# Scores of the large heads over three PSUM banks in place of two, the general ring over five in place of six

## What was changed

The eight banks are split 3 and 5 in place of 2 and 6. Pair p writes its two heads into banks 2p mod 3 and (2p+1) mod 3, so that consecutive pairs share one bank. The exponentials now signal after each head, the head in the shared bank first, and the scores of pair p wait for the first head of pair p-1 only. The order of the steps on every engine is as before; where the two banks are 2 and 0, ScalarE takes head 1 before head 0.

```diff
--- before.py
+++ after.py
@@ -47,6 +47,7 @@
 NQK, NROPE, NV, NPR, NPT, NO = 3, 2, 3, 2, 2, 12
 NPX = 8
 NVA = 3
+NXS = 3
 NLN = 4
 
 ATT = [(0, 0), (0, 1), (0, 2), (0, 3), (1, 0), (0, 4), (1, 1), (0, 5), (1, 2), (0, 6), (0, 7), (1, 3),
@@ -540,8 +541,7 @@
         ysc = part_of(hostP, P, 0, [2, CC * D])
 
         banks = ctx.enter_context(nc.psum_tensor("banks", [P, 8, 512], F32))
-        xs = banks[:, 0:2, :]
-        G = ring("general", banks[:, 2:8, :], 6)
+        G = ring("general", banks[:, NXS:8, :], 8 - NXS)
 
         s_first = signal("first_weights_loaded", 16)
         s_values = signal("value_weights_loaded", 16)
@@ -582,6 +582,11 @@
         def pair_of(g):
             L, b = ATT[g // NC]
             return L, b, g % NC
+
+        def score_banks(p):
+
+            a, b = 2 * p % NXS, (2 * p + 1) % NXS
+            return banks[:, min(a, b):max(a, b) + 1:abs(a - b), :], (0, 1) if a < b else (1, 0)
 
         def rope_of(g):
 
@@ -896,11 +901,12 @@
                 act.wait_ge(*s_dv.at(("max", p)))
                 if p >= NPR:
                     act.wait_ge(*G.filled(("t", p - NPR, 1)))
-                for r in range(2):
+                xs, order = score_banks(p)
+                for r in order:
                     for t, (lo, hi) in enumerate(((0, P), (P, 3 * P))):
                         ins = a.activation(probs[:, p % NPR, r, lo:hi], xs[:, r, lo:hi], ACT.Exp,
                                            bias=nmax[:, p % 2, t, r:r + 1], accum_out=sums[:, p % 2, t, r:r + 1])
-                ins.then_inc(*s_ac.inc(("exp", p)))
+                    ins.then_inc(*s_ac.inc(("exp", p, order.index(r))))
 
             def turned_copy(p, r):
                 key = ("t", p, r)
@@ -1066,12 +1072,13 @@
 
             def maxima(p):
                 dve.wait_ge(*s_sc.at(p))
+                xs = score_banks(p)[0]
                 v.tensor_reduce(nmax[:, p % 2, 0], xs[:, :, 0:P], AX.X, ALU.max, negate=True)
                 v.tensor_reduce(nmax[:, p % 2, 1], xs[:, :, P:3 * P], AX.X, ALU.max, negate=True)\
                     .then_inc(*s_dv.inc(("max", p)))
 
             def reciprocals(p):
-                dve.wait_ge(*s_ac.at(("exp", p)))
+                dve.wait_ge(*s_ac.at(("exp", p, 1)))
                 v.reciprocal(rsum[:, p % 2], sums[:, p % 2]).then_inc(*s_dv.inc(("rsum", p)))
 
             def turned_copy(p, r):
@@ -1456,7 +1463,8 @@
             def score(p):
                 L, b, c = pair_of(p)
                 if p:
-                    pe.wait_ge(*s_ac.at(("exp", p - 1)))
+                    pe.wait_ge(*s_ac.at(("exp", p - 1, 0)))
+                xs = score_banks(p)[0]
                 for r in range(2):
                     masked(xs[:, r, 0:P], mask, first=True)
                     masked(xs[:, r, 2 * P:3 * P], mask)
```

## The computation

```python
def _L0_attn_ref(x, wq, wk, wv, wo):
    ...
    q, k, v = (proj(wq), proj(wk), proj(wv))
    scores = jnp.einsum('bhqd,bhkd->bhqk', q, k) * scale
    causal = jnp.tril(jnp.ones((S, S), dtype=bool))
    scores = jnp.where(causal, scores, -jnp.inf)
    probs = jax.nn.softmax(scores, axis=-1)
    out = jnp.einsum('bhqk,bhkd->bhqd', probs, v)
    out = out.transpose(0, 2, 1, 3).reshape(B, S, N_HEADS * HEAD_DIM)
    return jnp.einsum('bse,he->bsh', out, wo)
...
    x = _layernorm(x + _L0_attn_ref(x, ...), axis=-1)
    x = _layernorm(x + _L0_xattn_ref(x, ctx_512, ...), axis=-1)
    x = _layernorm(x + _L0_ffn_ref(x, ...), axis=-1)
    x = _layernorm(x + _L1_attn_ref(x, ...), axis=-1)
    x = _layernorm(x + _L1_xattn_ref(x, ctx_512, ...), axis=-1)
    x = _layernorm(x + _L1_ffn_ref(x, ...), axis=-1)
    return x
```

## Where the time went without the edit

| | us |
|---|---|
| median of 3 runs | 1337.56 |
| lowest, highest | 1335.82, 1346.32 |
| the profiled execution's own time | 1341.51 |
| its span in the profile | 1339.7 |
| TensorE busy | 1145.6 (86%) |
| VectorE busy | 858.1 (64%) |
| ScalarE busy | 734.5 (55%) |
| GpSimd busy | 567.5 (42%) |

### Profiler output for the unedited kernel

How to read it: one execution, slowest core, us unless ns; L and a number is a source line. 1 busy time by engine, 2 the same in 40 slices (tenths; PEclk the granted TensorE clock), 3 DMA queues, 4 the chain that set the end, 5 groups by cost and what they waited for, 6 DMA issues and landing times.

```text
span 1339.7 us, 28492 instructions
## 1 busy us (share of the span) xinstructions
PE 1145.6 (86%) x9850; PEld 839.9 (63%) x9850; DVE 858.1 (64%) x2481; ACT 734.5 (55%) x2210; POOL 567.5 (42%) x636
## 2 busy tenths in 40 slices
PE   6789999899998989999998899998999987762870
PEld 4567677576776666766776666766666665431650
DVE  4457567577677867775775777787778786442004
ACT  3545656466575665666656556665665664432320
POOL 4332332354334632463225456555546554123352
PEclk9999999699999999998999999999999999665995
DMA  9321201221112211221002222222212222301113
GB/s 254 96 79 28 80 20 32 58 78 53 33 59 55 69 41 33 77 61 60 20 2 86 53 56 72 70 55 66 77 47 74 51 81 88 103 11 47 37 49 97
DMA packets 75757, 84.05 MB, mean 63 GB/s; under 512 B 13589, under 2 KB 56772, under 8 KB 75616
## 3 DMA queue, kind: packets, MB, share of 16 engines
q1 hardware_dynamic: 71216, 73.90, 19.4%
q0 software_dynamic: 3104, 7.97, 2.0%
q10 hardware_dynamic: 1296, 0.36, 0.1%
HBM read 46.37 MB, written 18.94 MB: 49 GB/s over the span
## 4 chain that ended last, share of the span: by engine, by line
PE 57%; DVE 14%; ACT 10%; issue 9%; POOL 5%; DMA 3%; SPq 1%; POOLq 0%; ACTq 0%; DVEq 0%
PE banks L1442 7%; PE banks L1492 7%; ACT hostX L901 7%; PE banks L1593 5%; PE banks L1472 4%; PE banks L1426 4%; PE banks L1506 4%; PE banks L1469 4%; PE banks L1579 3%; PE banks L1552 2%; PE banks L1623 2%; PE banks L1481 2%; DVE nm L1158 2%; PE banks L1785 2%; PE banks L1452 2%
## 5 line engine op out<-in xcount | busy, mean ns | idle before, releaser
L780 POOL TENSOR_TENSOR hostX<-hostX,rsum 128x256 f32<-128x256 f32 (+1 forms) x256 | 206.7, 829 | 317.0 <-DVE rsum L1075 315.1
L989 ACT ACTIVATE hostP<-banks 128x512 f32<-128x512 f32 (+1 forms) x384 | 217.0, 572 | 105.1 <-PE banks L1579 70.6
L901 ACT ACTIVATE hostX<-banks,nmax 128x128 f32<-128x128 f32 (+1 forms) x512 | 208.2, 429 | 0.0
L1158 DVE TENSOR_REDUCE nm<-banks 128x2 f32<-128x512 f32 x256 | 173.5, 682 | 47.3 <-PE banks L1552 46.0
L1481 PE MATMUL banks<-ident,hostX 128*128 128x128 f32 x768 | 118.9, 275 | 5.5 <-DVE nm L1158 4.5
L1593 PE MATMUL banks<-hostP,va 128*32 128x256 f32 (+1 forms) x1536 | 105.3, 395 | 15.6 <-ACT hostP L989 14.5
L1492 PE MATMUL banks<-hostX 128*64 128x256 f32 (+1 forms) x1024 | 116.1, 349 | 2.3 <-DVE hostX L1082 1.8
L1579 PE MATMUL banks<-hostS 75*128 75x256 bf16 x512 | 104.0, 293 | 8.7 <-DMA hostS<-nmp 5.0
L901 ACT ACTIVATION_READ_ACCUMULATOR hostX<-banks,nmax 128x1 f32 x512 | 110.7, 216 | 0.0
L1426 PE MATMUL banks<-mask,identb 128*128 128x128 bf16 x768 | 86.1, 225 | 27.0 <-ACT hostX L901 25.9
L1492 PEld LDWEIGHTS banks<-hostX 128*64 128x64 f32 x1024 | 64.5, 140 | 66.9 <-issue 49.2
(11 more groups left out here) (290 smaller groups left out, 2529.8 us busy)
## 6 DMA issues: line engine op xcount, KB each, us to landing
hostX<-hostX SPq DMA_DIRECT2D x256, 64.0 KB, 2.0
hostS<-parts_d SPq DMA_DIRECT2D x48, 288.0 KB
hostS<-parts_d SPq DMA_DIRECT2D x144, 96.0 KB
parts_d<-part SPq DMA_DIRECT2D x48, 192.0 KB, 2.3
hostX<-in_m_w SPq DMA_DIRECT2D x16, 256.0 KB, 6.1
slots_d<-hostP POOLq DMA_DIRECT2D x1, 2080.0 KB, 15.6
hostS<-slots_d SPq DMA_DIRECT2D x8, 260.0 KB, 2.8
sums_d<-hostP POOLq DMA_DIRECT2D x1, 2048.0 KB, 14.6
```

The source lines that it names most:

```text
L780: ins = g.tensor_tensor(out=here, in0=here, op=ALU.mult, in1=rsum[:, p % 2, t].unsqueeze(2).to_broadcast([P, 2, hi - lo]))
L901: ins = a.activation(probs[:, p % NPR, r, lo:hi], xs[:, r, lo:hi], ACT.Exp, bias=nmax[:, p % 2, t, r:r + 1], accum_out=sums[:, p % 2, t, r ...
L989: a.activation(px[:, m % NPX, 0:width], G.bank(key)[:, 0:width], ACT.Exp)\
L1158: ins = v.tensor_reduce(nm[:, n % 2, :, h], s.rearrange("p (t n) -> p t n", t=2), AX.X, ALU.max, negate=True)
```

## A guess before measuring

The prediction took TensorE to bound the kernel while the large attention runs. From 1337.6 us it subtracted 12 us for earlier scores and added 5 us for the smaller ring: about 1331 us, 8 times in 10 between 1315 and 1354.

## Timing with the edit

Run time went up by 0.82%.

The kernel with the change took 1347.12 us (median of 20 runs, 1343.1 to 1353.93), the one before 1336.55 us (median of 20, 1325.93 to 1346.32). The ratio is 1.0082, 95% interval 1.0064 to 1.0101: slower by 0.8%, where 0.5% faster was forecast. In a second comparison, in other rounds (the last experiment), the ratio was 1.0022, interval 1.0000 to 1.0044. One of the 17 executions of the kernel before in that comparison took 5922.8 us and is left out of its ratio. So the change costs between nothing and one per cent; it never gained.

A forecast was written before the change was run, and what follows sets the result against it.

The forecast's parts named there:

- That TensorE bounds the kernel, and that only the few per cent that it idles can move: Large attention, 500 to 700 us: TensorE is busy 189.6 of 200 us, so the change touches only its idle time.
- That the wait at the scores loses 20 us: Mask matmul heading the scores: of 25.9 us waiting for the previous pair's exponentials, in 34 waits, 20 us go.
- That 60% of it, 12 us, reaches the end: Whole kernel: of the 20 us removed at the scores, 12 us shorten the run; TensorE meets its feeding engines sooner.
- That a ring of five costs 5 us: General ring: waits of 4.5 us (turns) and 2.3 us (small heads' scores) rise by 7 us, 5 us after hiding.
- The way to the slower side: ScalarE holds ring banks behind a pair's four exponentials, 2.6 us, which five banks no longer bridge: about 1358 us.
- The 32 us: Slower case: each second of the 128 pairs stalls TensorE 0.5 us more, adding 32 us.

The follow-up runs named there:

- the last experiment: The whole change and the change with scores waiting for both heads, run in the same rounds on another chip: 1344.23 and 1355.17 us, kernel before 1342.36 us.

## Looking back

### Why the prediction was wrong

The forecast was 1331 us: 20 us of waiting at the scores removed, 12 us of that reaching the end, 5 us added by the smaller ring. The kernel took 1347.12 us for 1336.55 us, ratio 1.0082 (1.0064 to 1.0101): inside the stated range of 1315 to 1354 us, but slower where faster was forecast. The main cause is the bank taken from the general ring. With that bank removed alone, and everything else as before, the kernel took 1353.32 us for 1337.03 us, ratio 1.0117 (1.0074 to 1.0159). In another comparison, five ring banks with the three rotating score banks but without the earlier scores cost 0.8%, about 11 us. The earlier scores give back 5 to 11 us of these 11 to 16 us, and what is left is the loss.

- **That TensorE bounds the kernel, and that only the few per cent that it idles can move.** The first is right: it was busy 189.6 of 200 us from 500 to 700 us before and 189.3 after, and the exponentials and their accumulator reads took 428 and 216 ns for 429 and 216 ns. The second bounds a gain only. Stalls also went into busy time: with five ring banks alone the span grew by 17.4 us, 6.7 us of it busy time with the same matmuls.
- **That the wait at the scores loses 20 us.** Right: TensorE's wait for the exponentials went from 25.9 to 6.3 us. About 3 us of that come with the smaller ring, as the wait was 22.7 us with five ring banks alone.
- **That 60% of it, 12 us, reaches the end.** Somewhat high: it is 5 to 11 us. The changed kernel with the scores waiting for both heads differs in this wait alone. It was 5.3 us slower than the change where the two were measured apart (1352.4 for 1347.1 us) and 10.9 us by the medians where they ran in the same rounds (1355.17 for 1344.23 us; 7.8 us by the ratios). The rest met other waits. A part of these is seen: the turns idled 0.7 to 2.2 us longer than with the whole wait, and TensorE waited 3.7 us for the turned probabilities of ScalarE, a wait that was 0.4 us before and with the whole wait. Where the remainder goes was not isolated.
- **That a ring of five costs 5 us.** This is the step that failed, by a factor of two to three: it costs 11 to 16 us (1.0117; 1.0112 and 1.0080 with the rotation added). The forecast took two wait rows that named a ring reader, 4.5 us ahead of the turns and 2.3 us ahead of the small heads' scores, and let them double. Those two rows hardly changed (3.6 and 2.5 us after). To let the waiting double was about right; what was doubled was too small. Counted by bank from the semaphore events, 76 starts were bound by the ring before and 137 after, 30 us and 61 us of excess. The two rows hold 7 of the 30 us. They miss the rest for two reasons. First, the ring's waits are scattered: whoever reads a bank late holds up whichever result comes five places later. The small heads' values waited 5.9 us for VectorE's row maxima instead of 0.5 us; most other waits that appeared hold 1.4 us or less each, under a dozen pairs of lines. Second, many are shorter than a matmul's own passage and are booked as busy. With a ring of four the same 9850 matmuls showed 34.5 us more busy time at the same clock, as much again as the 35.4 us more of idle time. The forecast also gave each reader a fifth less time before its bank is needed again; the median from release to reuse fell by 29% with five banks alone, from 1.84 to 1.31 us.
- **The way to the slower side.** The forecast named the ring as the strongest threat, with a stall of 0.5 us at every second pair, because ScalarE reads ring banks only behind a pair's four exponentials. That the ring is the threat was right, the reader was mostly another: of the 31 us by which the ring-bound excess rose, about 21 us are behind reads on VectorE and 9 us behind reads on ScalarE, and the part directly behind a pair's exponentials rose by 1 us, to 3 us. Whether a read on VectorE was late because VectorE itself had waited for ScalarE was not looked into. The 32 us agree with the 31 us of excess by luck; only 11 to 16 us reached the end.
- **The rotation itself.** It costs nothing that shows. With three rotating banks, a strided view for the maxima and a signal for each head, but with the wait for the whole pair, the kernel took 1352.41 us, against 1353.32 us with the ring of five alone; each spread over 13 to 15 us.

Why one bank matters so much is in the reuse time. The median time from a bank's release to its next use was 1.84 us with six banks, 1.26 us with five in the changed kernel and 0.82 us with four. Each bank less turns more late readers into stalls, and the price rises: 16 us for the sixth bank, 56 us for the fifth (1337.03, 1353.32 and 1409.47 us with six, five and four banks and nothing else changed). The Trainium skill, on the page Perfetto Trace Analysis, section Optimizing Tensor Performance, says that independent groups should rotate through different PSUM banks so that the evacuation of one overlaps the next group's matmuls. These runs agree, and they put a price on the sixth and fifth bank of such a rotation.

### What to carry to other kernels

A bank moved from a shared ring to a private rotation should be priced over all users of the ring, by the starts that follow right on a bank's release, and not by the wait rows that name one reader: here two such rows showed 7 us, the count showed 30 us, and the bank was worth 11 to 16 us. Where a bank is to be taken away, the cheapest test is to take it away alone. And a wait of 20 us taken off a saturated engine gave 5 to 11 us; a part of the rest is seen in that engine's other waits.

### What the runs showed of the hardware

- Two matmuls of 64 rows each in different halves of the array start 6 to 7 ns apart and run side by side when they follow each other in the program. Issued head by head, two matmuls took as long (0.49 us) as four that alternate between the heads. With that order and a signal for each head, and a ring of six, the kernel took 1455.18 us, 8.65% over before, though its wait at the scores had fallen to 6.4 us.
- TensorE's busy time is not a measure of work: it rose from 1145.6 to 1180.1 us with the same matmuls at the same granted clock (0.929, 0.928), when the ring had four banks. The starts of its matmuls show 34 us more of delay inside the busy time.
- Two comparisons of the same pair of kernels, made apart, gave 1.0082 (1.0064 to 1.0101) and 1.0022 (1.0000 to 1.0044). The intervals do not meet, so a difference of half a per cent in a kernel like this should be taken between kernels run beside each other.
